# Softmax denominators spread by DMA and normalised on GpSimd, and row maxima from 64-row products of two heads side by side

## The chip, the cores and the metric

The kernel runs on one NeuronCore of a Trainium2 chip. The metric is the device time of one execution in microseconds, and of several runs the median counts. Besides it there is one profiled execution, whose trace tells what every engine did; its rows are what the prediction is made from. The engines are TensorE (PE, its weight loads PEld), VectorE (DVE), ScalarE (ACT), GpSimd (POOL) and SyncE (SP), which here only issues transfers.

## The reference

A batch of 16 sequences of 512 tokens with 256 features is normalised, then goes through an attention block with low-rank projections and, beside it, through a mixture of 8 experts with a balanced assignment. Cut to what the change touches (16 heads of 64 features, `s` = 512):

```python
mu = jnp.mean(x, axis=-1, keepdims=True)
var = jnp.mean((x - mu) ** 2, axis=-1, keepdims=True)
h = (x - mu) * jax.lax.rsqrt(var + LN_EPS) * ln_scale + ln_bias
c_q, c_kv = h @ w_down_q.T, h @ w_down_kv.T
q, k = rope(c_q @ w_up_q.T), rope(c_kv @ w_up_k.T)      # per head
v = c_kv @ w_up_v.T
scores = jnp.einsum('bhqd,bhkd->bhqk', q, k) * scale
attn = jax.nn.softmax(scores, axis=-1)
out = jnp.einsum('bhqk,bhkd->bhqd', attn, v)
out = out.transpose(0, 2, 1, 3).reshape(b, s, H * DH) @ w_out.T + residual
# and at the end: x + attention(xn) + experts(xn), xn = layernorm(x)
```

## The kernel before

**Stages.** A load of constants, the layer norm stage (four groups of four sequences: statistics, the doubly normalised rows z, the base rows that both blocks' residuals add to, and the expert scores), the attention stage over 16 sequences, and the expert stage. The layer norm stage writes z and base side by side as 1 MB a sequence to a scratch in HBM (`rows_scratch`). SyncE reloads a slot of x for the next group only when z (VectorE) and base (ScalarE, L204) of that slot have been computed (L95 to L100).

**Attention.** The 16 heads go in 8 pairs, one pair after the other (the code counts them from p = 0, so the fifth pair is p = 4); each engine has its own written-out order for one pair `p` (`body`), and semaphores tie them. A loop of 7 turns runs two sequences a turn (even and odd), and the last two sequences stand behind it. Numbers are kept to more than the fast format's precision by splitting them: a value in high and low halves (`kA` has k's high half for a head in that head's 64 rows and the low half in the other 64; `qC` has q's high half in both; `kB` and `qD` the rest). Products of such halves are the matrix products with 128 rows.

**What is done for pair g.** TensorE projects k and q two pairs ahead into the bank `xb` (L485 to L487); VectorE multiplies by the rotation tables (`rotate`, L940); SyncE moves the second product across neighbouring partitions (`cross`, L417, L418); GpSimd adds (`sum_k` L1056, `sum_q` L1050); ScalarE rounds to the high halves (`rounded`, L727, L730); VectorE and GpSimd take the low halves (`k_rest` L924, `q_rest` L929 and L1043); SyncE copies the high halves to the other 64 rows (`stack`, L431, L432). One pair ahead, the row maxima of the scores are found: four times `maxima` (L546), each with two products of 128 rows into `mb`, and `reduce` (L933) on VectorE between one and the next, since `mb` is one buffer. The maxima are transposed (L551), copied (L718) and put by DMA into the row 64 of `qD` (L438), so that `scores` (L564, L565) come out with the maximum subtracted. ScalarE exponentiates (L737). The value products are `times_v` (L575), the denominators come from a product with ones (`denominators`, L587), which gives every sum 32 times over in `xb`.

**Denominators.** VectorE transposes them in blocks (`den_rows`, L948), TensorE merges the two half sums of each head (`den_merged`, L594), VectorE takes the reciprocals (L952), transposes them back (L954) and multiplies the output by them (`normalise`, L961). The next pair's `times_v` waits for that product (`o_done`). After the eighth pair `out_pair` (L615) multiplies all eight outputs by the output weights.

**Orders for one pair.** TensorE: maxima 0, projection of k, scores 0, maxima 1, scores 1, projection of q, scores 2, maxima 2, merge, scores 3, (z transposes at p = 4, latents at p = 5), routing total, maxima 3, value products 0 to 2, transposition of the maxima, denominators, value product 3. VectorE: first routing steps, den_rows, k_rest of head 1 (next pair), red0, rotate k, red1, rotate q, reciprocals, normalise, red2, routing total, q_rest, red3, k_rest of head 0 (pair after next), second routing steps. The routing steps are a search for each expert's tokens, a few small operations a pair, in the first 14 sequences, none of them in the last two pairs of an odd sequence. GpSimd: q_rest, sum_k, sum_q, and in the last two sequences scatters of the routing result (L1063). SyncE: stack of head 0, maxima to `qD`, stack of head 1, cross k, cross q.

## Time and profile before

| | |
|---|---|
| median of 3 runs | 3257.4 us (3252.59 to 3260.29) |
| profiled execution | 3254.68 us, its span 3252.8 us |
| TensorE busy | 2807.8 us, 86% |
| VectorE busy | 2105.6 us, 65% |
| ScalarE busy | 1174.9 us, 36% |
| GpSimd busy | 871.4 us, 27% |
| mean granted TensorE clock | 0.914 of full speed |
| constants and layer norm | 0 to 140 us |
| attention | 140 to about 2829 us |
| experts | from about 2829 us |

Busy time is what instructions took on an engine; matrix products overlap, so the start of the next one tells more than a duration. In the rows further down a number in brackets is the time an engine stood still ahead of an instruction, with the instruction that released it; "issue" is time with no such cause in the profile.

### The profile page before, as it was taken

The numbers are of one execution on the slowest core, as the hardware profiler recorded it, in microseconds if no ns is written. First come the engines' busy times: TensorE is split into PE (matmuls) and PEld (weight loads), VectorE is DVE, ScalarE is ACT, GpSimd is POOL, SyncE is SP. The second block draws the span as 40 slices with busy tenths as digits, with TensorE's granted clock in tenths as the row PEclk, the third lists the DMA queues.
The fourth block names the chain that finished last, engine by engine and source line by source line (L and its number), as shares of the span: only waits on it lengthen the run. The fifth ranks groups of instructions, "written<-read, shape, count | busy, mean of one in ns | idle before, by whom it ended". The sixth has DMA issues, their size and how long they took to land. (4 is left out here: it accounts for less than half of the span.)

```text
span 3252.8 us, 43436 instructions
## 1 busy us (share of the span) xinstructions
PE 2807.8 (86%) x12978; PEld 1713.7 (53%) x12978; DVE 2105.6 (65%) x3174; ACT 1174.9 (36%) x1575; POOL 871.4 (27%) x657
## 2 busy tenths in 40 slices
PE   3579988998889888988898889888988887599998
PEld 1244545554545455545454545454545453388887
DVE  4468675867586758675867586758675545256665
ACT  3434343434343434343434343434343322133332
POOL 2122221212121212121213121312132433234433
PEclk8779999999999999999999999999999888799999
DMA  6322221222122212222222222222223322232431
GB/s 221 141 65 69 59 69 56 68 59 67 57 69 59 66 57 69 59 66 58 68 59 66 60 66 60 65 60 66 62 62 59 55 50 49 60 117 92 126 114 39
DMA packets 161957, 234.92 MB, mean 72 GB/s; under 512 B 34096, under 2 KB 79152, under 8 KB 161712
## 3 DMA queue, kind: packets, MB, share of 16 engines
q1 hardware_dynamic: 151344, 206.80, 22.2%
q0 software_dynamic: 10368, 25.21, 2.4%
q8 instruction: 110, 1.80, 0.2%
q14 instruction: 135, 1.11, 0.1%
HBM read 63.59 MB, written 33.59 MB: 30 GB/s over the span
## 5 line engine op out<-in xcount | busy, mean ns | idle before, releaser
L737 ACT ACTIVATE at_probs<-at_ring 128x1024 f32<-128x1024 f32 x512 | 525.4, 1026 | 777.9 <-PE at_ring L565 777.8
L933 DVE TENSOR_REDUCE at_mx<-at_maxima 128x2 f32<-128x1024 f32 x512 | 624.0, 1219 | 166.0 <-PE at_maxima L546 161.7
L575 PE MATMUL at_out<-at_probs,at_V 128*64 128x512 f32 x2048 | 624.9, 742 | 0.8 <-DVE at_oT L961 0.8
L546 PE MATMUL at_maxima<-at_kA,at_qC 128*128 128x512 f32 x1024 | 374.5, 449 | 210.7 <-DVE at_mx L933 171.7
L1056 POOL TENSOR_TENSOR at_kr<-at_rot,at_crossed 128x512 f32<-128x512 f32 x128 | 164.2, 1283 | 1308.1 <-DMA at_crossed<-at_rot 1308.1
L564 PE MATMUL at_ring<-at_qC,at_kA 128*128 128x512 f32 x1024 | 437.6, 427 | 27.1 <-issue 27.1
L565 PE MATMUL at_ring<-at_qD,at_kB 65*128 65x512 f32 x1024 | 423.6, 414 | 0.0
L546 PEld LDWEIGHTS at_maxima<-at_kA,at_qC 128*128 128x128 f32 x1024 | 181.0, 200 | 365.9 <-DVE at_mx L933 204.2
L575 PEld LDWEIGHTS at_out<-at_probs,at_V 128*64 128x64 f32 x2048 | 153.3, 166 | 396.4 <-issue 388.2
L940 DVE TENSOR_TENSOR at_rot<-at_mixed,at_turns 128x1024 f32<-128x1024 f32 x256 | 313.5, 1225 | 56.8 <-PE at_mixed L487 42.7
L924 DVE TENSOR_TENSOR at_kA<-at_kr,at_kA 64x512 fp32r<-64x512 f32 x256 | 204.8, 800 | 195.3 <-ACT at_kA L730 187.8
L727 ACT CAST at_qC<-at_qr 64x512 fp32r<-64x512 f32 x256 | 157.7, 616 | 417.3 <-POOL at_qr L1050 414.2
L1050 POOL TENSOR_TENSOR at_qr<-at_rot,at_crossed 128x512 f32<-128x512 f32 x128 | 162.0, 1266 | 346.2 <-DVE at_qD L929 295.3
L587 PE MATMUL at_mixed<-at_probs,ones 128*32 128x512 f32 x2048 | 246.2, 598 | 9.2 <-DVE at_rt_work L857 9.2
L564 PEld LDWEIGHTS at_ring<-at_qC,at_kA 128*128 128x128 f32 x1024 | 207.7, 203 | 77.3 <-issue 32.2
L1043 POOL TENSOR_TENSOR at_qD<-at_qr,at_qC 64x512 fp32r<-64x512 f32 x128 | 212.1, 1657 | 107.7 <-ACT at_kA L730 107.5
L565 PEld LDWEIGHTS at_ring<-at_qD,at_kB 65*128 65x128 f32 x1024 | 207.7, 203 | 43.4
L615 PE MATMUL at_maxima<-at_wo,at_oT 128*128 128x256 f32 x1024 | 228.9, 382 | 0.0
L615 PEld LDWEIGHTS at_maxima<-at_wo,at_oT 128*128 128x128 f32 x1024 | 192.0, 190 | 37.8 <-issue 13.0
L1274 PE MATMUL ff_ps_o<-ff_w,ff_hh 128*128 128x256 f32 x1536 | 201.8, 283 | 9.3 <-DVE ff_hh L1365 9.3
L1274 PEld LDWEIGHTS ff_ps_o<-ff_w,ff_hh 128*128 128x128 f32 x1536 | 197.5, 188 | 20.5 <-DVE ff_hh L1365 12.0
L948 DVE STREAM_TRANSPOSE at_rec<-at_mixed 128x512 f32<-128x512 f32 x128 | 91.8, 717 | 136.9 <-PE at_mixed L587 124.7
(163 smaller groups left out, 3479.4 us busy)
## 6 DMA issues: line engine op xcount, KB each, us to landing
at_crossed<-at_rot SPq DMA_DIRECT2D x512, 128.0 KB, 2.0
at_qC<-at_qC SPq DMA_DIRECT2D x256, 128.0 KB, 2.2
at_kB<-at_kA SPq DMA_DIRECT2D x256, 128.0 KB, 2.4
rows_scratch<-ln_zb SPq DMA_DIRECT2D x16, 1024.0 KB, 8.5
at_zr<-rows_scratch SPq DMA_DIRECT2D x32, 512.0 KB, 3.5
ff_raw<-in_w SPq DMA_DIRECT2D x16, 1024.0 KB, 8.0
ln_x<-in_x SPq DMA_DIRECT2D x16, 512.0 KB, 3.8
rows_scratch<-at_zr SPq DMA_DIRECT2D x16, 512.0 KB, 3.3
```

The lines of the kernel that those rows point to most:

```text
L546: last = T.matmul(mb[:, i], qC[:, par, head, q * P:(q + 1) * P], kA[:, par, head], start=True, stop=True)
L564: T.matmul(slot[:, head], kA[:, par, head, keys], qC[:, par, head], start=True, stop=False)
L565: last = T.matmul(slot[:, head], kB[0:DH + 1, par, head, keys], qD[0:DH + 1, par, head], start=False, stop=True)
L575: last = T.matmul(po[head * DH:(head + 1) * DH], V[:, kt, h * DH:(h + 1) * DH], probs[:, p % 2, kt, head], start=(kt == 0), stop=(kt == TQ ...
L587: last = T.matmul(xb[r:r + 32], t["ones"][:, 0:32], probs[:, p % 2, 2 * half + j, head], start=(half == 0), stop=(half == TQ // 2 - 1))
L615: last = T.matmul(mb[:, q // 2, (q % 2) * D:(q % 2 + 1) * D], oT[:, p, q * P:(q + 1) * P], wo[:, p], start=(p == 0 and q % 2 == 0), stop=( ...
L737: A.activation(probs[:, p % 2, kt], ring[ring_local(b, "S", p, kt) % 2][:], ACT.Exp, scale=SCALE).then_inc(ring_read, 1)
L924: V_.tensor_tensor(kA[o, par, head], kr[s], kA[s, par, head].bitcast(F32), ALU.subtract).then_inc(alo_ready, 1)
L933: V_.tensor_reduce(mx[:, 2 * j:2 * j + 2], mb[:], AX.X, ALU.max, negate=True).then_inc(m_read, 1)
L940: V_.tensor_tensor(rot[:, 0 if what == "q" else 1], xb[:].unsqueeze(1).broadcast_to([P, 2, S]), turns[:], ALU.mult).then_inc(x_read, 1)
L1043: G.tensor_tensor(qD[0:DH, p % 2, 0], qr[0:DH], qC[0:DH, p % 2, 0].bitcast(F32), ALU.subtract).then_inc(qlo_ready, 1)
L1274: last = T.matmul(acc(q), xx, ww, start=(f == 0 and m == 0 and q % 2 == 0), stop=(f == NF - 1 and m == 2), skip_group_check=True)
```

## The change

The layer norm stage stores z alone. The base rows are computed where they are used: the row factors stay in `base_rows`, attention loads x instead of the base, and ScalarE applies the factors at p = 6 (`residual`). The product with ones still gives the denominators, but ScalarE copies them and the unnormalised output to SBUF; SyncE gathers the four sum rows into 128 partitions by 4 columns (four transfers), VectorE adds the two halves and takes the reciprocals (two operations on 8 elements a partition), SyncE writes them to HBM as two rows and reads them back spread over 128 partitions, and GpSimd multiplies the output. `times_v` of the next pair waits for the copy and not for the product. The row maxima use the high halves alone: a product of 64 rows for each head, head 0 in rows 0 to 63 and head 1 in rows 64 to 127, into the two banks of `mb`; they wait for the rounded halves and no longer for the stacking transfers or `k_rest`, which the scores wait for now. Some of the routing's work tiles share their space.

```diff
-        zb = sb("ln_zb", [P, GB, TQ, 2 * D])
+        zb = sb("ln_zb", [P, GB, TQ, D])
...
-                    sp.wait_ge(sem["base_ready"], GB * i + k + 1)
-                    sp.sem_inc(sem["passed"], 1)
...
-                    sp.dma_start(t["rows_by_seq"][GB * i + k], zb[:, k]).then_inc(sem[f"stored{k}"], 16)
+                    sp.dma_start(t["rows_by_seq"][GB * i + k][:, :, 0:D], zb[:, k]).then_inc(sem[f"stored{k}"], 16)
...
+                nc.vector.tensor_copy(t["base_rows"][:, :, bass.ds(GB * TQ * i, GB * TQ)],
+                                      rows[:, 1:3].rearrange("p w g t -> p w (g t)")).then_inc(sem["base_ready"], 1)
...
-                act.wait_ge(sem["rows_ready"], i + 1)
-                for j in range(GB + 1):
-                    if j < GB:
-                        act.wait_ge(sem[f"stored{j}"], 16 * i + 16)
-                        for q in range(TQ):
-                            last = nc.scalar.activation(zb[:, j, q, D:2 * D], x[:, j, q], ACT.Identity,
-                                                        bias=rows[:, 2, j, q:q + 1], scale=rows[:, 1, j, q:q + 1])
...
+            def gather_sums(xs, g, p):
+
+                sp.wait_ge(rec_ready, g + REC0)
+                sp.sem_inc(reload, 1)
+                sp.wait_ge(x_read, x_at(xs, ("den", p)) + 1)
+                sp.sem_inc(reload, 1)
+                for r in range(4):
+                    sp.dma_start(den_col[:, r], den[32 * r:32 * r + 1].rearrange("o (p c) -> o p c", c=QC)).then_inc(den_gathered, 16)
+
+            def rows_of_reciprocals(g):
+
+                sp.wait_ge(rec_loaded, 16 * g + 16 * REC0)
+                sp.sem_inc(reload, 1)
+                sp.wait_ge(rec_ready, g + 1 + REC0)
+                sp.sem_inc(reload, 1)
+                sp.dma_start(t["rec_rows"].rearrange("h (p c) -> p h c", c=QC), rec_col[:]).then_inc(rec_row, 16)
+
+            def spread_reciprocals(g):
+
+                sp.wait_ge(o_done, g + O0)
+                sp.sem_inc(reload, 1)
+                sp.wait_ge(rec_row, 16 * (g + 1) + 16 * REC0)
+                sp.sem_inc(reload, 1)
+                sp.dma_start(rec[:], t["rec_rows"].unsqueeze(1).broadcast_to([2, DH, S])).then_inc(rec_loaded, 16)
+
             def body(i, odd, last_two):
...
+                    if p:
+                        gather_sums(xs, g - 1, p - 1)
                     if not last or p + 2 < PAIRS:
-                        for what in ("k", "q"):
-                            cross(x_at(xs, (what, p + 2)), what, g + 2)
+                        cross(x_at(xs, ("k", p + 2)), "k", g + 2)
+                    if p:
+                        rows_of_reciprocals(g - 1)
+                    if not last or p + 2 < PAIRS:
+                        cross(x_at(xs, ("q", p + 2)), "q", g + 2)
+                    if p:
+                        spread_reciprocals(g - 1)
...
-                        sp.dma_start(zr[:], t["rows_by_seq"][b][:, :, D:2 * D]).then_inc(res_loaded, 16)
+                        sp.dma_start(zr[:], t["x"][b].rearrange("(t p) d -> p t d", p=P)).then_inc(res_loaded, 16)
+                g = PAIRS * b + PAIRS - 1
+                gather_sums(xs, g, PAIRS - 1)
+                rows_of_reciprocals(g)
+                spread_reciprocals(g)
...
-                if j % 2 == 0:
-                    pe.wait_ge(alo_ready, 2 * g + head + 1)
-                    pe.wait_ge(q_stacked[head], 16 * (g + 1))
-                for i in range(2):
-                    q = 2 * (j % 2) + i
-                    last = T.matmul(mb[:, i], qC[:, par, head, q * P:(q + 1) * P], kA[:, par, head], start=True, stop=True)
+                if j == 0:
+                    pe.wait_ge(hi_ready, 2 * g + 2)
+                for head in range(2):
+                    s = slice(head * DH, (head + 1) * DH)
+                    last = T.matmul(mb[:, head], qC[s, par, head, j * P:(j + 1) * P], kA[s, par, head], start=True, stop=True)
                 last.then_inc(m_full, 1)
...
                     pe.wait_ge(m_rows, 16 * (g + 1))
                     pe.wait_ge(qlo_ready, 2 * g + 2)
+                    pe.wait_ge(alo_ready, 2 * g + 2)
                     for head in range(2):
+                        pe.wait_ge(q_stacked[head], 16 * (g + 1))
                         pe.wait_ge(k_stacked[head], 16 * (g + 1))
...
-                    pe.wait_ge(o_done, g + O0)
+                    pe.wait_ge(o_copied, g + O0)
...
-            def den_merged(xs, p):
-
-                pe.wait_ge(x_read, x_at(xs, ("sum", p)))
-                T.matmul(xb[:, 0:S // 32], t["merge"][:], rec[:, ::32], start=True, stop=True).then_inc(x_full, 1)
...
+            def residual(b):
+                act.wait_ge(base_taken, b + 1)
+                act.wait_ge(res_loaded, 16 * b + 16)
+                for q in range(TQ):
+                    last = A.activation(zr[:, q], zr[:, q], ACT.Identity, bias=base[:, 1, q:q + 1], scale=base[:, 0, q:q + 1])
+                last.then_inc(base_ready, 1)
...
+            def sums_copied(xs, g, p):
+                act.wait_ge(x_full, x_at(xs, ("den", p)) + 1)
+                act.wait_ge(den_gathered, 64 * g + 64 * REC0)
+                A.copy(den[:], xb[:]).then_inc(x_read, 1)
+
+            def out_copied(b, g, p):
+                act.wait_ge(pv_full, g + 1 + PV0)
+                if p == 0:
+                    act.wait_ge(out_full, b + OUT0)
+                A.copy(oT[:, p], po[:]).then_inc(o_copied, 1)
 
...
+                    if p == 6:
+                        residual(b)
                     if p == 5 and not last:
                         latent(b + 1, ring_at(b, "c"), x_at(xs, ("q", PAIRS - 1)) + 1)
+                    sums_copied(xs, g, p)
+                    out_copied(b, g, p)
...
-                V_.tensor_reduce(mx[:, 2 * j:2 * j + 2], mb[:], AX.X, ALU.max, negate=True).then_inc(m_read, 1)
+                V_.tensor_reduce(mx[:, j::TQ], mb[:], AX.X, ALU.max, negate=True).then_inc(m_read, 1)
...
-            def den_rows(xs, g, p):
-                dve.wait_ge(x_full, x_at(xs, ("den", p)) + 1)
-
-
-                dve.wait_ge(o_done, g + O0)
-                V_.transpose(rec[:], xb[:]).then_inc(x_read, 1)
-
-            def reciprocals(xs, g, p):
-                dve.wait_ge(x_full, x_at(xs, ("sum", p)) + 1)
-                V_.reciprocal(rec_col[:], xb[:, 0:S // 32]).then_inc(x_read, 1)
-                dve.wait_ge(x_read, x_at(xs, ("sum", p)) + 1)
-                V_.transpose(rec[:], rec_col[:].unsqueeze(2).broadcast_to([P, S // 32, 32])).then_inc(rec_step, 1)
-
-            def normalise(b, last, g, p):
-                dve.wait_ge(rec_step, g + 1)
-                dve.wait_ge(pv_full, g + 1 + PV0)
-                if p == 0:
-                    dve.wait_ge(out_full, b + OUT0)
-                V_.tensor_tensor(oT[:, p], po[:], rec[:], ALU.mult).then_inc(o_done, 1)
+            def reciprocals(g):
+                dve.wait_ge(den_gathered, 64 * (g + 1) + 64 * REC0)
+                V_.tensor_tensor(den_sum[:], den_col[:, 0::2], den_col[:, 1::2], ALU.add).then_inc(den_summed, 1)
+                dve.wait_ge(den_summed, g + 1)
+                dve.wait_ge(rec_row, 16 * g + 16 * REC0)
+                V_.reciprocal(rec_col[:], den_sum[:]).then_inc(rec_ready, 1)
...
-                        reciprocals(xs, g - 1, p - 1)
-                        normalise(b, last, g - 1, p - 1)
+                        reciprocals(g - 1)
...
+            def normalise(g, p):
+                pool.wait_ge(rec_loaded, 16 * (g + 1) + 16 * REC0)
+                pool.wait_ge(o_copied, g + 1 + O0)
+                G.tensor_tensor(oT[:, p], oT[:, p], rec[:], ALU.mult).then_inc(o_done, 1)
...
+                    if p:
+                        normalise(g - 1, p - 1)
```

## Rows read from the trace of the kernel before

**Rows 1.** The page, part 1: busy time of each engine, its share, instructions

```profile
PE 2807.8 (86%) x12978; PEld 1713.7 (53%) x12978; DVE 2105.6 (65%) x3174; ACT 1174.9 (36%) x1575; POOL 871.4 (27%) x657
```

**Rows 2.** Stretches: us, busy PE, PEld, DVE, ACT, POOL, clock, DMA share, GB/s

```profile
0.00:140.00 140.00, 68.97 (x256) 31.88 (x256) 66.78 (x232) 58.92 (x100) 31.30 (x45) 0.84 0.59 207
140.00:2829.00 2689.00, 2356.33 (x10290) 1337.18 (x10290) 1788.78 (x2606) 985.76 (x1296) 681.15 (x480) 0.91 0.22 61
```

**Rows 3.** Waits from 200 to 2780 us: in total, times, longest

```profile
PE at_maxima L546 <- DVE at_mx L933: 165.6, 111, 1.9
```

**Rows 4.** Time line of TensorE, one pair: start, duration, instruction, [idle before]

```profile
1038.17 0.74 PE L546 MATMUL at_maxima<-at_kA,at_qC 128*128 128x512 f32 x2
...
1045.22 0.28 PE L602 MATMUL at_mixed<-at_rt_cnt,ones 128*128 128x7 f32 x2
1047.30 0.73 PE L546 MATMUL at_maxima<-at_kA,at_qC 128*128 128x512 f32 x2 [1.80 <-DVE at_mx L933]
1047.96 4.49 PE L575 MATMUL at_out<-at_probs,at_V 128*64 128x512 f32 x12
...
1052.59 1.92 PE L587 MATMUL at_mixed<-at_probs,ones 128*32 128x512 f32 x16
1054.44 1.08 PE L575 MATMUL at_out<-at_probs,at_V 128*64 128x512 f32 x4
1055.45 0.73 PE L546 MATMUL at_maxima<-at_kA,at_qC 128*128 128x512 f32 x2
```

**Rows 5.** Time line of TensorE in two other pairs, second and fifth

```profile
1028.69 1.22 PE L546 MATMUL at_maxima<-at_kA,at_qC 128*128 128x512 f32 x2 [1.81 <-DVE at_mx L933]
1029.84 5.34 PE L575 MATMUL at_out<-at_probs,at_V 128*64 128x512 f32 x12
...
1082.19 0.73 PE L546 MATMUL at_maxima<-at_kA,at_qC 128*128 128x512 f32 x2 [0.93 <-DVE at_mx L933]
1082.85 2.79 PE L575 MATMUL at_out<-at_probs,at_V 128*64 128x512 f32 x12
```

**Rows 6.** Time line of VectorE, the pair of rows 4

```profile
1038.95 1.23 DVE L933 TENSOR_REDUCE at_mx<-at_maxima 128x2 f32<-128x1024 f32 x1 [0.22 <-PE at_maxima L546]
...
1042.68 1.23 DVE L940 TENSOR_TENSOR at_rot<-at_mixed,at_turns 128x1024 f32<-128x1024 f32 x1
...
1046.04 1.21 DVE L933 TENSOR_REDUCE at_mx<-at_maxima 128x2 f32<-128x1024 f32 x1
...
1050.68 0.69 DVE L924 TENSOR_TENSOR at_kA<-at_kr,at_kA 64x512 fp32r<-64x512 f32 x1 [1.38 <-ACT at_kA L730]
...
1054.58 0.72 DVE L948 STREAM_TRANSPOSE at_rec<-at_mixed 128x512 f32<-128x512 f32 x1 [0.56 <-PE at_mixed L587]
...
1056.22 1.23 DVE L933 TENSOR_REDUCE at_mx<-at_maxima 128x2 f32<-128x1024 f32 x1 [0.20 <-PE at_maxima L546]
```

**Rows 7.** Time lines of SyncE's queue and of GpSimd, the same pair

```profile
1044.59 0.59 SPq L418 DMA_DIRECT2D at_crossed<-at_rot  x1
...
1048.21 1.27 POOL L1050 TENSOR_TENSOR at_qr<-at_rot,at_crossed 128x512 f32<-128x512 f32 x1 [2.55 <-DVE at_qD L929]
```

**Rows 8.** Time lines of VectorE and GpSimd, sixth pair, where they meet

```profile
1107.42 2.51 DVE L924 TENSOR_TENSOR at_kA<-at_kr,at_kA 64x512 fp32r<-64x512 f32 x1
...
1107.03 2.35 POOL L1038 TENSOR_TENSOR at_cl<-at_h,at_cl 128x1024 fp32r<-128x1024 f32 x1 [5.96 <-ACT at_cl L711]
```

**Rows 9.** Time line of TensorE at a sequence's end: output products

```profile
1150.43 8.88 PE L615 MATMUL at_maxima<-at_wo,at_oT 128*128 128x256 f32 x40
```

**Rows 10.** Waits of SyncE's queue: in total, times, longest

```profile
SPq L98 <- ACT ln_zb L204: 29.6, 15, 3.2
```

**Rows 11.** DMA issues: line engine operation, count, KB each, us to landing

```profile
at_crossed<-at_rot SPq DMA_DIRECT2D x512, 128.0 KB, 2.0
...
at_zr<-rows_scratch SPq DMA_DIRECT2D x32, 512.0 KB, 3.5
...
ff_idx<-order_scratch SPq DMA_DIRECT2D x8, 4.0 KB, 2.1
```

112 lines of the change are left out of this document (56 added, 56 removed).

## The prediction

> **What bounds the kernel now.** I read the page first, then the stretches, then the waits, then the time line of one pair of heads on every engine. TensorE is busy for 86% of the span and no other engine comes near [rows 1]. By stage, attention takes 2689 of 3253 us at a granted clock of 0.91, and what is ahead of it, constants and layer norm, 140 us at 59% DMA [rows 2]. A mean of 0.91 between the two levels of 2.4 and 1.2 GHz is 18% of the stage at the lower one, so about 240 us of it are lost to the clock. The waits name what TensorE waits for most: 111 times, 166 us in all, for VectorE's maxima reduction [rows 3].
>
> One pair shows both losses [rows 4]. TensorE works without a gap from 1038.17 to 1045.5, stands still for 1.80 us before the fourth maxima product, and then runs the twelve value products at half clock: 4.49 us, where 2.79 are enough elsewhere [rows 5]. The next pair begins at 1055.45: a period of 17.28 us, of which 1.80 are the gap and 1.70 the lower clock, and 13.8 are work at 2.4 GHz. A gap of 0.93 us is not followed by the lower clock (the 2.79 us); the 1.81 us gap of the second pair of a sequence is, and there the twelve take 5.34 us [rows 5].
>
> Why TensorE waits stands in VectorE's rows [rows 6]: the rotation of q starts at 1042.68 and ends at 1043.91, but the third reduction starts only at 1046.04. The 2.13 us between hold the denominators' reciprocal, transposition and the normalising product. VectorE's own period is also 17.27 us, red0 at 1038.95 to red0 at 1056.22. So two loops of nearly one length lie side by side, and shortening one makes the other the bound. That is what decides this change.
>
> **The change, part by part.**
> *VectorE, removed.* From the 2.13 us go all but two operations on 8 elements a partition, for which the short routing operations are the nearest rows. I take 0.45 us for the two with their waits (0.3 to 0.7): 1.7 us saved ahead of the third reduction. The transposition of the denominators, 0.72 us, and the 0.56 us wait for TensorE ahead of it also go, 1.3 us between the routing steps and the next k_rest [rows 6].
> *TensorE, removed.* Two small merging products of 16 columns, of no account while it waits.
> *TensorE, maxima.* Four times a pair two 128-row products become two 64-row products on different halves of the array, writing different banks. Two full ones took 0.66 us with a wait ahead [rows 4]. Narrow products do run side by side here: twelve that use half the array's columns take 2.79 us, 0.23 each, and sixteen of the same length that use a quarter take 1.92, 0.12 each [rows 4, 5]. If halves of the rows do the same, 0.23 us is saved each time, 0.9 a pair. The other end is that nothing runs together and each change of shape adds what it adds now: four value instructions begin at 1054.44 and what follows starts 1.01 us later, 0.08 above a third of the twelve's 2.79, so at most 0.2 us each time is lost, 0.8 a pair. I take zero, with both ends in the range; in the pairs that wait anyway neither end shows.
> The Trainium skill, "TensorEngine Tiling (Array Packing)", section Tiling Modes, says that changing the tiling mode drains the engine. By that rule the saving of these products is given back at their two borders, by the bare speed-up it is 0.9 us a pair; the rows just read have a small price at such a border.
> *ScalarE, added.* Copies of the denominators and of the output, 512 elements a partition each, by the transposition of the same tile some 0.7 us apiece [rows 6], at the end of each pair. It is 36% busy [rows 1] and waits for TensorE there, so this is hidden, except in the seventh pair, where four residual operations of half that length (in proportion 1.4 us, to 2) stand ahead of the denominator copy and TensorE's next projection waits about 1 us for it.
> *DMA and SyncE, added.* Six issues a pair; four gather the sums after the pair's end and have some 5 us until they are needed. Two matter. The row of reciprocals is put between the two k crossings and the two q crossings on SyncE's queue, and waits for VectorE's reciprocal, itself behind the q rotation. The second half of the q crossing was issued at 1044.59 and landed 2.0 us later, at 1046.6 [rows 7, 11]; now 0.3 us for the reciprocal and 0.6 for the issue ahead come first: 1047.5. GpSimd's q sum began at 1048.21, gated by VectorE's q_rest [rows 7]; q_rest comes 1.7 us earlier, the crossing 0.9 later, so the sum begins at about 1047.6. Of the 1.7 us only 0.6 arrive at the k_rest that waits for this sum through ScalarE: 1050.1 instead of 1050.68.
> *GpSimd, added.* The product of 128x512, by the q sum's row 1.27 us. The reciprocals' row lands about 1046.7 (4 KB in small pieces took 2.1 us, 512 KB took 3.5 [rows 11]), the broadcast of 256 KB about 2.5 to 3.3 us behind its issue, and the product runs from 1049.4 to 1050.7 or a little later. There VectorE meets it: k_rest, issued 0.39 us after a long GpSimd operation, took 2.51 us, ending 0.55 after GpSimd did [rows 8]. So k_rest starts not at 1050.1 but near 1050.7, and with GpSimd's own q_rest behind it the routing steps end 0.3 us later than they would.
> The Trainium skill, "GPSIMD Engine Reference", section Key points, says that GpSimd shares its SBUF interfaces with VectorE operations that have two SBUF inputs. By that rule the product moved to GpSimd still costs VectorE time; without it this loop would be some 0.6 to 0.9 us shorter.
>
> **The new loop.** From red0 at 1038.95: k_rest at 1050.7, where it was; the stretch to the next k_rest, 3.90 us to the transposition [rows 6], less the 0.56 wait, and no transposition, plus 0.3: 1054.3; red0 at 1055.05. That is 16.1 us, 1.2 below now. TensorE would be done at 13.8, so its gap doesn't go: it moves from the fourth maxima product to the second, which waits for red0, and is about 2.0 us long. Both gaps of 1.8 us shown [rows 4, 5] were followed by the lower clock. Now what follows the gap is scores and the q projection, which VectorE's q rotation waits for, so the lower clock lengthens the loop: 2.5 us lie between red0's end at 1040.18 and the rotation's start at 1042.68 [rows 6], and at half speed for about half of them that is 1.3 us more. Loop: 17.4 us, against 17.27. In pairs with routing steps the change gives nothing back.
>
> What is gained is where VectorE has less to do. The second pair of each sequence has no reciprocals ahead of it: 1.81 us of gap and 2.55 of clock (5.34 less 2.79) [rows 5], 4.4 us. The seventh pair, and in odd sequences the eighth, have no routing, or other waits ahead: 3.5 us (1.80 + 1.70), the eighth 1 us less for the residual. Against these stands a slow fifth pair that has none now, 1.5 us. 4.4 + 3.5 + 2.5/2 - 1.5 - 0.6 for the others is 7 us a sequence, 14 sequences: 100 us. Of the last two, which route nothing but scatter through GpSimd, I expect no gain, since more transfers queue there.
>
> **Ends of the sequence.** The last pair's denominators now pass copy, four gathers, reciprocal, row, broadcast and product: 0.8 for the copy, 4.1 for the gathers (four issues of 0.5 and 2.1 to landing), 0.5, 2.2 for the row, 2.6 for the broadcast and 1.3, 11.5 us. Five of eight output products took 8.88 us [rows 9], so seven take 12.4, plus 1.0 for the last value product: 13.4. Hidden, by 1.9 us.
>
> **Layer norm stage.** The reload of x waited 15 times, 30 us, for ScalarE's base rows [rows 10], which are gone: 2 us in each of the three groups that follow one another, 6 us, is the one end. The other is the traffic: 16 stores lose 0.5 MB each, 8 MB, which at the stage's 207 GB/s [rows 2] are 39 us, had they all been waited for. Loads wait for neither once they are issued earlier, and the four stores that end the stage lose 2 MB, 10 us. I take 17 us, both together.
>
> Sum against the profiled execution, 3254.7 us: 3254.7 - 100 - 17 = 3138. The median shown is 2.7 us above it, so **3140 us**.
>
> **Rivals.**
> *No lower clock behind the moved gap.* For it: gaps of 0.93 us have none, and if the GpSimd product or the crossing comes a little sooner the gap is below 1.5 us. The loop is 15.4 to 16.1, 1.2 to 1.9 below now, in some 6 x 14 = 84 pairs, and the fifth pair isn't slow: 110 to 180 us more, 2960 to 3030. Chance 0.27.
> *TensorE bound.* Crossing and product both out of VectorE's way, period 13.9: 3.4 us in 112 pairs, about 380 us, 2860. Against it: the chain of rows 6 and 7. Chance 0.07.
> *The halves don't run side by side.* The change then doesn't do what it says; 0.8 us in the some 40 pairs that TensorE bounds, 35 us: 3175. Chance 0.12.
> *Slower: small pieces.* Five transfers a pair are in pieces of 16 bytes, and the q crossing queues behind one of them. If that one holds the DMA queue for d more, every routed and unrouted pair is d longer, 112 d. At d = 1.1 us the gain is used up; at 2 us it is 3250 + 100 = 3350, and the sequence's end no longer hides its chain. For it: nothing in the trace sends such pieces in the pair loop; against it 4 KB in small pieces lands in 2.1 us [rows 11]. Chance 0.12.
> The forecast itself 0.42.
>
> **Chances.** A measurement of this kernel can tell about 0.2% from no change. Faster 0.85, within 0.2% 0.03, slower 0.12. The range of 8 in 10 reaches from the first rival to just above the time of now: 2970 to 3260.
>
> **What would show it.** In the profile after: the 1.8 us gap gone before the fourth maxima product, and one of about 2 us before the second; the lower clock now behind that; GpSimd's product ending at or after the ScalarE casts, and k_rest stretched beside it; periods near 17.4 us with routing and 14 to 15 without; two 64-row products starting together. It is wrong if the new gap stays below 1.5 us, if the reciprocals' transfer delays the crossing by over 1 us, or if the output products wait for the last product.

## The result, and the profile after

The changed kernel takes **3469.96 us**, median of 4 runs (3456.96 to 3483.86), against 3258.76 (3252.59 to 3260.29) on the same chip: a ratio of 1.0653, 95% interval 1.0604 to 1.0701. It is slower by 211 us, where 3140 was forecast. The profiled execution has a span of 3475.0 us.

The page, part 1, which answers to [rows 1], and then the stretches that answer to [rows 2] (columns as there):

```profile
PE 2868.7 (83%) x12722; PEld 1687.6 (49%) x12722; DVE 1838.9 (53%) x2938; ACT 1304.0 (38%) x1831; POOL 995.0 (29%) x785
```

```profile
0.00:125.00 125.00, 65.62 (x256) 31.66 (x256) 67.68 (x242) 28.29 (x36) 31.35 (x45) 0.86 0.51 166
125.00:3047.00 2922.00, 2419.42 (x10034) 1310.41 (x10034) 1520.28 (x2360) 1145.39 (x1616) 803.80 (x608) 0.86 0.25 67
```

VectorE has 267 us less to do, ScalarE and GpSimd 129 and 124 us more. No engine but TensorE is busy for more than 53% of the span, yet attention takes 2922 us, 233 more, and its granted clock fell from 0.91 to 0.86. By the start of the transposition of the maxima, which comes once a pair, the inner sequences (all but the first and the last two) take 172.7 us each where they took 162.0, the last two together 420 us where they took 351. Layer norm won: the first transposition starts at 170.1 us, 17.7 earlier.

The waits from 200 to 3000 us (in total, times, longest):

```profile
POOL at_oT L1094 <- DMA at_rec<-rec_scratch: 749.6, 126, 18.7
...
PE at_ring L599 <- DMA at_qD<-at_mrows: 95.5, 50, 7.1
PE at_maxima L579 <- ACT at_kA L756: 81.3, 27, 9.2
PE at_maxima L645 <- POOL at_oT L1094: 64.0, 15, 12.1
PE at_maxima L579 <- DVE at_mx L981: 55.4, 72, 3.2
```

The wait that the change went for did shrink, 166 us [rows 3] to 55. GpSimd, though, waits 126 times, 750 us in all, for the spread of the reciprocals, 6 us each time. One pair on SyncE's queue, VectorE, GpSimd and TensorE shows what that does:

```profile
1057.45 0.20 DVE L996 RECIPROCAL at_rec_col<-at_den_sum 128x8 f32<-128x8 f32 x1
...
1057.75 0.38 SPq L454 DMA_DIRECT2D rec_scratch<-at_rec_col  x1
...
1060.20 0.59 SPq L462 DMA_DIRECT2D at_rec<-rec_scratch  x1
...
1065.89 0.47 SPq L429 DMA_DIRECT2D at_qC<-at_qC  x1
...
1067.60 1.26 POOL L1094 TENSOR_TENSOR at_oT<-at_oT,at_rec 128x512 f32<-128x512 f32 x1 [5.28 <-DMA at_rec<-rec_scratch]
...
1068.82 1.29 POOL L1076 TENSOR_TENSOR at_qD<-at_qr,at_qC 64x512 fp32r<-64x512 f32 x1
```

```profile
1066.07 0.40 PE L521 MATMUL at_mixed<-at_cl,at_wk 128*128 128x512 f32 x1
1068.97 0.50 PE L599 MATMUL at_ring<-at_qC,at_kA 128*128 128x512 f32 x1 [2.51 <-DMA at_qD<-at_mrows]
```

From issue to the product's start 7.4 us pass. Queued behind the product on GpSimd stand the remainder of the next pair's queries (L1076) and the rotation sums; queued behind the spread on the DMA engines stand the stacking transfers and the row of maxima, for which TensorE's next scores wait 2.5 us. The DMA issues between 1000 and 2000 us (KB each, median us to landing) show the second of these in numbers:

```profile
at_crossed<-at_rot SPq DMA_DIRECT2D x186, 128.0 KB, 2.0
...
at_qC<-at_qC SPq DMA_DIRECT2D x92, 128.0 KB, 2.8
at_kB<-at_kA SPq DMA_DIRECT2D x92, 128.0 KB, 2.9
...
at_den_col<-at_den SPq DMA_DIRECT2D x185, 2.0 KB, 2.1
at_zr<-in_x SPq DMA_DIRECT2D x5, 512.0 KB, 8.8
```

In the kernel before, the same view gives 2.2 and 2.4 us for the two stacking transfers; the rotation's crossings, which the prediction watched, kept their 2.0.

### The profile page after: what moved, and what is told of

It reads as the page before. It is cut to its first block and busy times, and to the rows that moved or that the text cites. A ratio compares the mean times of both kernels' runs of the same rounds, so it can differ in the third digit from the quotient of the medians.

```text
span 3475.0 us, 44928 instructions
## 1 busy us (share of the span) xinstructions
PE 2868.7 (83%) x12722; PEld 1687.6 (49%) x12722; DVE 1838.9 (53%) x2938; ACT 1304.0 (38%) x1831; POOL 995.0 (29%) x785
## 5 line engine op out<-in xcount | busy, mean ns | idle before, releaser
L599 PE MATMUL at_ring<-at_qC,at_kA 128*128 128x512 f32 x1024 | 527.5, 515 | 130.8 <-DMA at_qD<-at_mrows 95.5
L610 PE MATMUL at_out<-at_probs,at_V 128*64 128x512 f32 x2048 | 517.3, 628 | 0.0
L600 PE MATMUL at_ring<-at_qD,at_kB 65*128 65x512 f32 x1024 | 487.0, 476 | 0.0
L579 PE MATMUL at_maxima<-at_kA,at_qC 64*128 64x512 f32 x1024 | 284.4, 551 | 146.3 <-ACT at_kA L756 81.3
L1094 POOL TENSOR_TENSOR at_oT<-at_oT,at_rec 128x512 f32<-128x512 f32 x128 | 165.8, 1295 | 782.0 <-DMA at_rec<-rec_scratch 782.0
L599 PEld LDWEIGHTS at_ring<-at_qC,at_kA 128*128 128x128 f32 x1024 | 241.0, 235 | 285.7 <-issue 134.4
L579 PEld LDWEIGHTS at_maxima<-at_kA,at_qC 64*128 64x128 f32 x1024 | 105.4, 202 | 387.7 <-issue 221.2
L610 PEld LDWEIGHTS at_out<-at_probs,at_V 128*64 128x64 f32 x2048 | 128.7, 140 | 299.6 <-issue 265.2
L600 PEld LDWEIGHTS at_ring<-at_qD,at_kB 65*128 65x128 f32 x1024 | 244.6, 239 | 45.2
L1315 PEld LDWEIGHTS ff_ps_o<-ff_w,ff_hh 128*128 128x128 f32 x1536 | 197.5, 188 | 20.0 <-DVE ff_hh L1406 11.5
L791 ACT COPY at_V<-at_ring 128x1024 f32<-128x1024 f32 x64 | 65.0, 1015 | 342.0 <-PE at_ring L521 342.0
```

The costliest lines, as they stand in the source:

```text
L579: last = T.matmul(mb[:, head], qC[s, par, head, j * P:(j + 1) * P], kA[s, par, head], start=True, stop=True)
L599: T.matmul(slot[:, head], kA[:, par, head, keys], qC[:, par, head], start=True, stop=False)
L600: last = T.matmul(slot[:, head], kB[0:DH + 1, par, head, keys], qD[0:DH + 1, par, head], start=False, stop=True)
L610: last = T.matmul(po[head * DH:(head + 1) * DH], V[:, kt, h * DH:(h + 1) * DH], probs[:, p % 2, kt, head], start=(kt == 0), stop=(kt == TQ ...
L1094: G.tensor_tensor(oT[:, p], oT[:, p], rec[:], ALU.mult).then_inc(o_done, 1)
L1315: last = T.matmul(acc(q), xx, ww, start=(f == 0 and m == 0 and q % 2 == 0), stop=(f == NF - 1 and m == 2), skip_group_check=True)
```

## The experiments

Each kernel is compared with the kernel before, run beside it on the same chip; the ratio is given with its 95% interval. Differences within a batch are of the medians; across batches they are of the ratios, times 3257 us. The batches are e1 to e4, e5 to e8, e9 to e12, e13 to e15 and e16 to e18. In the code, three dots stand for lines left out. First the parts by themselves.

**e1: the maxima part alone, on the kernel before.**

```diff
...
-                    pe.wait_ge(alo_ready, 2 * g + head + 1)
-                    pe.wait_ge(q_stacked[head], 16 * (g + 1))
...
-                    last = T.matmul(mb[:, i], qC[:, par, head, q * P:(q + 1) * P], kA[:, par, head], start=True, stop=True)
+                if j == 0:
+                    pe.wait_ge(hi_ready, 2 * g + 2)
+                for head in range(2):
+                    s = slice(head * DH, (head + 1) * DH)
+                    last = T.matmul(mb[:, head], qC[s, par, head, j * P:(j + 1) * P], kA[s, par, head], start=True, stop=True)
...
```

> The kernel before with one part of the change: row maxima from 64-row products of the high halves, two heads side by side, waiting for the rounded halves and no longer for the stacking transfers and k_rest. Theory A (the broadcast of the reciprocals from two rows of HBM is what costs, the maxima part is harmless): TensorE loses its waits for the stacking transfers (about 39 us in all) and a few tenths of a us a pair, VectorE's loop is as it was, so 3220 to 3250 us. Rival B (the 64-row products and their changes of shape are what makes the changed kernel slow): above 3350 us.

Measured: 3317.84 us, ratio 1.0199 (1.0156 to 1.0243). Neither theory had it: this part, priced at nothing, costs 67 us alone.

**e2: e1 with the residual's base rows** (kept as scale and bias; the residual made in attention).

```diff
...
+                    if p == 6:
+                        residual(b)
...
```

> The kernel before with the maxima part and the base part (layer norm stores z alone, ScalarE makes the base rows at p = 6), the denominators as before. It is the changed kernel without the denominators' way through DMA and GpSimd. Theory A: all of the loss is in the denominators, so this gains the 17.7 us that the layer norm stage gained plus the first experiment's gain: 3200 to 3235 us, faster than before. Rival B: above 3350 us.

Measured: 3307.52 us, 1.0161 (1.0120 to 1.0201), outside both theories. The base rows won 10 us beside e1, with intervals that overlap.

**e5: the base rows alone, on the kernel before.**

```diff
...
-                        sp.dma_start(zr[:], t["rows_by_seq"][b][:, :, D:2 * D]).then_inc(res_loaded, 16)
+                        sp.dma_start(zr[:], t["x"][b].rearrange("(t p) d -> p t d", p=P)).then_inc(res_loaded, 16)
...
```

> The kernel before with one part of the change alone: the layer norm's base rows are kept as scale and bias and the residual is made in the attention stage by ScalarE at the seventh pair. In the changed kernel this took 17.7 us off the layer norm stage (first transposition of maxima at 170.1 us instead of 187.9), and between the runs of the maxima alone and of maxima with this part it was worth 10 us in all. Theory A, the 17.7 us stand and the attention stage gives some back: 3228 to 3248 us. Rival B, the 512 KB of x read in the sixth pair and four ScalarE instructions at the seventh cost as much as the start wins: 3250 to 3270 us.

Measured: 3229.06 us, 0.9925 (0.9901 to 0.9949), as theory A had it. This part is good by itself; its first transposition of maxima comes at 168.8 us instead of 187.8, and four of the inner sequences take 157 us instead of 160.4.

**e4: the change with the 128-row maxima of before.**

```diff
...
-                    last = T.matmul(mb[:, head], qC[s, par, head, j * P:(j + 1) * P], kA[s, par, head], start=True, stop=True)
...
+                    last = T.matmul(mb[:, i], qC[:, par, head, q * P:(q + 1) * P], kA[:, par, head], start=True, stop=True)
...
```

> The changed kernel with the old maxima part put back (128-row products, waiting for the stacking transfers and k_rest). Theory A: the denominators' part is the loss, and since stacking transfers now land about 1 us later and the maxima wait for them again, it is the same or worse than the changed kernel: 3470 to 3560 us. Rival B: back near 3260 us.

Measured: 3436.29 us, 1.0591 (1.0538 to 1.0643), below theory A's range and far above rival B. So the denominators by DMA are what makes the change slow. Its waits of TensorE:

```profile
PE at_maxima L580 <- DMA at_qC<-at_qC: 342.1, 102, 15.1
PE at_maxima L644 <- POOL at_oT L1093: 89.1, 17, 23.3
PE at_maxima L580 <- DVE at_mx L980: 67.4, 114, 1.9
```

Full maxima products need the stacked queries, and TensorE waits 342 us for this transfer. The half products need it only at the scores. The 64-row part costs 20 us here (e4 against the change, with intervals that overlap) and 67 us in e1; that the wait it avoids makes the difference is argued from this row, not shown.

**e3: the change, the spread reading 128 different rows.**

```diff
-                sp.dma_start(rec[:], t["rec_rows"].unsqueeze(1).broadcast_to([2, DH, S])).then_inc(rec_loaded, 16)
+                sp.dma_start(rec[:], t["x"][0].rearrange("(p u) d -> p (u d)", u=2)[0:P]).then_inc(rec_loaded, 16)
```

> The changed kernel, but the transfer that spreads the reciprocals reads 128 different rows of 2 KB of the input x instead of two rows 64 times each: same bytes, same number of pieces, same waits, so the multiplier is not the reciprocal. Theory A (reading the same 4 KB of HBM 64 times over is slow, 7.3 us from issue to landing in the profile, and holds up what is queued behind): landing falls to about 3 us, the maxima row no longer lands late, the last output product waits no more, and the time falls to about 3130 to 3250 us. Rival C (the five transfers in pieces of 16 bytes hold the queue) and rival D (SyncE stands in order behind the wait for the reciprocals' row): time stays at 3440 to 3480 us and the landing stays at 7 us or the waits stay where they are.

Measured: 3281.76 us, 1.0106 (1.0063 to 1.0150), 178 us less than the change and 32 above theory A's range, with the same bytes, the same waits and the same place on the queue. What it leaves out is the normalisation: the output is multiplied by rows of x, so it is a kernel for the time alone, as are e6, e8 and e17, whose spreads read x too. Its spread lands after:

```profile
DMA to landing us min/median/max: 2.5/2.8/12.2
```

**e6: e3 with the 128-row maxima.**

> The changed kernel with the spread reading 128 different rows of x instead of the two rows of reciprocals (so the multiplier is not the reciprocal) and the 128-row products for the maxima of before. Theory A, the maxima part costs here what it cost in the two other pairs of runs (34 us and 67 us): 3282 less that, 3215 to 3250 us, which would make the denominators by DMA, without the two shared rows, worth 0 to 30 us against the kernel before. Rival B, the maxima part costs only where the product on GpSimd comes late: 3275 to 3290 us.

Measured: 3178.40 us, 0.9767 (0.9739 to 0.9794), below theory A's range; the 64-row products cost 110 us here (e3 against e6). This is the denominators' part as the prediction had it, with the spread landing in 2.8 us, beside the base rows, and it is faster, though without the normalisation. Its stretch of attention, and what TensorE waits for in it:

```profile
125.00:2800.00 2675.00, 2258.53 (x10260) 1330.27 (x10261) 1573.75 (x2397) 1165.38 (x1636) 851.08 (x631) 0.94 0.29 77
```

```profile
PE at_maxima L580 <- DVE at_mx L980: 155.9, 146, 10.5
PE at_maxima L580 <- DMA at_qC<-at_qC: 69.1, 70, 4.0
PE at_maxima L644 <- POOL at_oT L1093: 23.1, 4, 16.6
```

The inner sequences take 153.9 us each (162.0 before), the last two 378 together (351).

**What makes the spread late: e7, e8, e9.** I took it for the 64 reads of each of two rows. e7 spreads from two rows in SBUF, e8 reads 16 rows 8 times each, e9 copies the reciprocals 8 times within HBM first and has the 128-row maxima.

```diff
...
+                for h in range(2):
+                    sp.dma_start(rec[DH * h + 1:DH * h + DH], rec[DH * h:DH * h + 1].unsqueeze(1).broadcast_to([1, DH - 1, S])).then_inc(rec_loaded, 16)
...
```

```diff
+                sp.dma_start(rec[:], t["x"][0].rearrange("(p u) d -> p (u d)", u=2)[0:16].unsqueeze(1).broadcast_to([16, 8, S])).then_inc(rec_loaded, 16)
```

```diff
+                sp.dma_start(t["rec_many"], t["rec_rows"].unsqueeze(1).broadcast_to([2, 8, S])).then_inc(rec_many, 16)
...
+                sp.dma_start(rec[:], t["rec_many"].rearrange("h n s -> (h n) s").unsqueeze(1).broadcast_to([16, 8, S])).then_inc(rec_loaded, 16)
```

> The changed kernel complete, but the reciprocals are written as two rows into SBUF (partitions 0 and 64 of the tile that the product reads) and spread from there to the 63 partitions behind each. Theory A, the late landing (7.4 us from issue to the product's start, against 2.9 with 128 different rows) is due to 64 reads each of the same two rows in HBM: landing 2.5 to 3.5 us and 3270 to 3310 us. Rival B, any source that is read 64 times is slow, in SBUF as in HBM: landing 6 to 8 us and 3430 to 3500 us.

> The changed kernel, with the spread reading 16 rows of x, each 8 times (the multiplier is not the reciprocal). With 64 reads of one row the product started 7.4 us after the issue, with one read of each row the landing was 2.9 us. Theory A, the reads of one row follow each other and the time grows with their number: 2.9 + 7/63 of 4.5 is 3.4 us, and 3285 to 3310 us. Rival B, what counts is that few places of HBM serve 256 KB, so that 16 rows are still slow: landing 5 us or more and 3370 to 3450 us.

> The changed kernel with the 128-row products for the maxima of before, and the two rows of reciprocals copied 8 times within HBM before they are spread, so that each row is read 8 times and not 64. The output is complete. With 128 different rows in place of the reciprocals this form took 3178 us; 8 reads of a row land in 3.3 us instead of 2.8, and the copy puts about 2.1 us (the landing of a transfer of a few KB) ahead of them: the product some 2.6 us later than there, 2 us earlier than with 64 reads. Theory A, the landing time is what cost the time: 3185 to 3260 us. Rival B, only the full 2.8 us keep the product out of the way of the rotations behind it: 3350 to 3440 us.

Measured: e7 3844.43 us, 1.1793 (1.1752 to 1.1834), slower than either theory; in one pair the product starts 10.2 us after the first of the two issues (992.03, 1002.18). e8 3293.03 us, 1.0121 (1.0078 to 1.0164), landing 3.3 us, both as theory A had them, a theory that e16 then overturned. e9 3301.98 us, 1.0115 (1.0076 to 1.0153), between its theories: SyncE's queue shows the copy issued at 1007.72 and the spread, which waits for it, at 1010.72, so that the product gained only about 1 us.

**e13, e14, e15: the product one pair later.** All move GpSimd's product one pair later in its order, behind the remainder of the next pair's queries but still ahead of the rotation sums, and all but e15 have the 128-row maxima; e13 keeps the change's transfer (first diff alone), e14 has the eight copies and issues the spread one pair later too, e15 is e14 with the 64-row products.

```diff
+                    if p > 1:
+                        normalise(g - 2, p - 2)
                     if ahead:
                         sum_k(g + 2)
                         sum_q(g + 2)
-                    if p:
-                        normalise(g - 1, p - 1)
...
```

```diff
...
+                    if p > 1:
+                        spread_reciprocals(g - 2)
                     if p:
-                        spread_reciprocals(g - 1)
+                        copy_reciprocals(g - 1)
...
```

> The changed kernel with the 128-row maxima of before, and GpSimd's product with the reciprocals moved one pair later, behind the rest of the next pair's queries; the spread still reads each row 64 times at its old place. With the product at its place this form took 3436 us. Theory A, the rotation sums behind the waiting product were what cost the time: 3200 to 3300 us. Rival B, the transfer itself holds the queues in front of the stacking, the row of maxima and the rotations (landings 2.9 instead of 2.3 us): 3380 to 3440 us.

> The run before it in this batch, but with eight copies in HBM, and the spread issued one pair later too, when the copy has long landed, so that SyncE's queue waits for no copy. The output is complete. With 128 different rows and no copy this form took 3178 us; the end of each sequence now has the copy and two products in its chain, 3 to 5 us more for 16 ends. Theory A: 3190 to 3260 us. Rival B, the transfers hold the queues whatever they read: 3290 us or more, as with the copies in line (3302 us).

> The run before it in this batch with the 64-row products of the change. Among 128-row products each step took 0.17 us longer, four steps a pair and 128 pairs: at most 87 us; on the kernel before it was 60 to 67, with 128 different rows 104. Theory A (switches of the form, wherever TensorE is the bound): 60 to 105 us above the run before it. Rival B (only with late transfers): within 30 us of it.

Measured: e13 3381.33 us, 1.0397 (1.0338 to 1.0457), against 1.0591 at the old place: the later place gives back 63 us of the 268 that lie between e4 and e6. TensorE's wait for the stacked queries stays, and GpSimd still waits for the spread, 427 us in all where it was 800 in e4:

```profile
POOL at_oT L1093 <- DMA at_rec<-rec_scratch: 427.0, 88, 21.4
PE at_maxima L580 <- DMA at_qC<-at_qC: 320.7, 107, 14.7
```

So e13 doesn't take the late product out of the way, it moves it behind one operation, and how the 268 us divide between the waiting product and the transfers behind the spread stays open. e14 3250.96 us, 0.9995 (0.9977 to 1.0013), no different from before. e15 3365.89 us, 1.0328 (1.0299 to 1.0357): with the faster spread the 64-row form costs 115 us, 10 above theory A's range.

**e16, e17, e18: reads of one row, or the number of engines?** Every fast spread had 16 or 128 as its outermost dimension, the slow one had 2. e16 keeps the 64 reads and makes it 64, e17 keeps the 2 and reads 128 different rows, both with 128-row maxima; e18 is the whole change with e16's line.

```diff
...
-                sp.dma_start(rec[:], t["rec_rows"].unsqueeze(1).broadcast_to([2, DH, S])).then_inc(rec_loaded, 16)
+                for h in range(2):
+                    sp.dma_start(rec[DH * h:DH * h + DH], t["rec_rows"][h:h + 1].broadcast_to([DH, S])).then_inc(rec_loaded, 16)
...
```

```diff
+                sp.dma_start(rec[:], t["x"][0].rearrange("(a r u) d -> a r (u d)", a=4, u=2)[0::2]).then_inc(rec_loaded, 16)
```

> The changed kernel with the 128-row maxima of before; the spread is two transfers, one a head, each from one row read 64 times to 64 partitions. The output is complete. With the one transfer, whose outermost dimension is 2, this form took 3436 us; with 128 different rows 3178 us. The Trainium skill, DMA: Bandwidth & Descriptors, section Why a DMA increments its semaphore by 16 and not by 1, says that a transfer is split over as many engines, up to 16, as divide its outermost dimension. Theory D (the number of engines): landing 2.8 to 3.5 us, 3170 to 3205 us. Theory H (many reads of the same row): landing 7 us, 3400 to 3450 us.

> The changed kernel with the 128-row maxima of before; the spread reads 128 different rows of x, in two groups of 64 that lie apart, so that the outermost dimension is 2 as in the change (the multiplier is not the reciprocal). Theory D (the number of engines): the product some 7 us after the issue, 3410 to 3450 us. Theory H (many reads of the same row): landing 2.8 us, 3165 to 3195 us.

> The whole changed kernel, but the spread as two transfers, one a head. With 128 different rows it took 3282 us, with the one transfer 3470 us. Theory D (the number of engines): 3270 to 3305 us, about 100 us above the run with the 128-row maxima in this batch. Theory H (many reads of the same row): 3450 to 3480 us.

Measured: e16 **3223.76 us**, 0.9923 (0.9894 to 0.9953); e17 3491.96 us, 1.0757 (1.0723 to 1.0791); e18 3291.97 us, 1.0108 (1.0077 to 1.0139), as theory D had it. The shape of the access decides, not the rows. The landing in e16, and the issue and the product in e17:

```profile
DMA to landing us min/median/max: 2.8/2.9/16.8
```

```profile
1006.61 0.63 SPq L462 DMA_DIRECT2D at_rec<-in_x  x1
...
1014.46 1.27 POOL L1093 TENSOR_TENSOR at_oT<-at_oT,at_rec 128x512 f32<-128x512 f32 x1 [3.11 <-DMA at_rec<-in_x]
```

From the (first) issue to the product's start the median of all 128 pairs is 8.2 us in e17, 7.8 in e4, 3.5 in e16 and 2.9 in e6. How many of the 16 DMA engines work on a spread shows in stretches in which nothing else moves, in the change, e17, e3 and e16 (columns as in [rows 2]; the last two are the DMA share and GB/s):

```profile
1061.75:1064.50 2.75, 2.75 (x21) 0.70 (x21) 0.92 (x4) 2.13 (x5) 0.56 (x1) 1.00 0.13 51
```

```profile
1009.75:1013.50 3.75, 3.24 (x24) 1.14 (x17) 0.91 (x3) 2.09 (x5) 1.27 (x1) 1.00 0.13 49
```

```profile
1017.00:1018.25 1.25, 1.25 (x9) 0.24 (x9) 0.00 (x0) 0.00 (x0) 0.00 (x0) 1.00 0.82 210
```

```profile
1004.50:1005.50 1.00, 1.00 (x7) 0.17 (x3) 0.00 (x0) 0.02 (x1) 0.95 (x1) 1.00 0.67 203
```

A share of 0.13 is two engines of 16, 0.82 is thirteen. e17 is slower than theory D's range, and 54 us slower than e4; why was not tried. e16 is 19 us above theory D's range and 51 above e6: it has two issues of 0.59 us where e6 has one of 0.35, and it reads one row 64 times; these two were not told apart. The stacking transfers of the queries land in 2.2 us in e16 and e6, in 3.9 in e17.

**Why the 64-row form costs time: e10, e11, e12.** On the kernel before, shape and order apart, with the waits for both halves left at the maxima: e10 has 64 rows in the old order (both products of a step on one head's 64 rows), e11 128 rows in the new order, e12 64 rows in the new order.

```diff
-                    last = T.matmul(mb[:, i], qC[:, par, head, q * P:(q + 1) * P], kA[:, par, head], start=True, stop=True)
+                    s = slice(head * DH, (head + 1) * DH)
+                    last = T.matmul(mb[:, i], qC[s, par, head, q * P:(q + 1) * P], kA[s, par, head], start=True, stop=True)
```

```diff
...
+                if j == 0:
+                    pe.wait_ge(alo_ready, 2 * g + 2)
+                    for head in range(2):
+                        pe.wait_ge(q_stacked[head], 16 * (g + 1))
+                for head in range(2):
+                    s = slice(0, P)
+                    last = T.matmul(mb[:, head], qC[s, par, head, j * P:(j + 1) * P], kA[s, par, head], start=True, stop=True)
...
```

> The kernel before, its maxima products cut to the 64 rows of the rounded halves, order and waits as before (the two products of a step are of the same head and the same 64 rows). The maxima part alone had cost 60 to 67 us. Theory A, the 64-row form itself costs it (switches between the two forms, and a lower clock behind them): 3300 to 3330 us. Rival B, it came from the order or the waits: 3250 to 3265 us.

> The kernel before with the order of the change: each of the four steps takes one quarter of the queries for both heads, with the 128-row products of before and the waits for both heads' halves at the first step. Theory A (the 64-row form costs the time): 3250 to 3275 us, the small excess because the first step now waits for the second head too. Rival B (the order costs it): 3300 to 3330 us.

> The same as the run before it in this batch, waits included, with 64-row products whose two heads can run side by side: it differs from the maxima part of the change only in that the waits for the remainders and the stacked halves stay at the maxima. Theory A (the form costs the time): 3310 to 3340 us, 45 to 65 us above the 128-row products in the same order. Rival B (it was the moved waits): within 10 us of the 128-row products in the same order.

Measured: e10 3417.83 us, 1.0468 (1.0439 to 1.0498); e11 3518.05 us, 1.0778 (1.0746 to 1.0809); e12 3634.91 us, 1.1130 (1.1094 to 1.1166). All three are slower than either of their theories. Both mechanisms are there, the form and the order with its waits. The form costs 152 us in the old order and 117 in the new; the new order with its waits 252. What saves e1, which differs from e12 in the waits alone, is that they moved away from the maxima: 303 us. The time line of TensorE around one step, in the kernel before, in e10 and in e1:

```profile
1040.15 0.39 PE L565 MATMUL at_ring<-at_qD,at_kB 65*128 65x512 f32 x1
1040.38 0.63 PE L546 MATMUL at_maxima<-at_kA,at_qC 128*128 128x512 f32 x2
1040.85 0.39 PE L564 MATMUL at_ring<-at_qC,at_kA 128*128 128x512 f32 x1
1041.08 0.40 PE L565 MATMUL at_ring<-at_qD,at_kB 65*128 65x512 f32 x1
```

```profile
1044.98 0.39 PE L566 MATMUL at_ring<-at_qD,at_kB 65*128 65x512 f32 x1
1045.30 0.73 PE L547 MATMUL at_maxima<-at_kA,at_qC 64*128 64x512 f32 x2
1045.96 0.50 PE L565 MATMUL at_ring<-at_qC,at_kA 128*128 128x512 f32 x1
1046.29 0.40 PE L566 MATMUL at_ring<-at_qD,at_kB 65*128 65x512 f32 x1
```

```profile
1052.21 0.40 PE L566 MATMUL at_ring<-at_qD,at_kB 65*128 65x512 f32 x1
1052.54 0.51 PE L545 MATMUL at_maxima<-at_kA,at_qC 64*128 64x512 f32 x2
1052.97 0.50 PE L565 MATMUL at_ring<-at_qC,at_kA 128*128 128x512 f32 x1
1053.31 0.40 PE L566 MATMUL at_ring<-at_qD,at_kB 65*128 65x512 f32 x1
```

From the product ahead of the step to the second behind it 0.93, 1.31 and 1.10 us pass. These are also the medians of the 143 such steps in each trace (0.94, 1.33 and 1.10). Among 128-row products each starts 0.23 to 0.24 us after the one ahead of it. In e10 all four starts of a step are some 0.33 us apart: the start behind each change of form comes 0.10 us later, and so does the one after that, 0.20 a change and 0.39 a step. In e1 the two narrow products start together, within 0.003 us, and what follows starts 0.43 us behind them. So they do run side by side, which saves the whole 0.23 us of a product, and the two changes of form cost 0.40: the step is 0.17 us longer. 0.17 us, four times a pair, 128 pairs: 87 us, if nothing hid it. In e10 most pairs are longer (18.0, 19.4, 16.4 and 18.4 us, third to sixth, where 17.3, 17.3, 15.9 and 17.4 stood). In e1 these four are hidden (17.1, 17.1, 16.0, 17.7), and the 67 us come at a few places: the first two of even sequences (40.8 + 24.0 for 37.9 + 20.0), the seventh of odd ones (24.6 for 21.7), the last two sequences (367 for 351). Such steps of 3 to 7 us are more than four borders; the clock is also lower, 0.888 against 0.914, as in e15 against e14 (0.889, 0.932). How the borders lead to it was not told apart. The Trainium skill, "TensorEngine Tiling (Array Packing)", section Tiling Modes, has TensorE drain at a change of mode; the trace agrees that a change costs time, 0.20 us each.

## Why the prediction was wrong, point by point

- **The spread, the failed step.** "The broadcast of 256 KB about 2.5 to 3.3 us behind its issue" was taken from the bytes [rows 11], and no row of a transfer of this shape stood behind it. It took 7.4. With another shape and the same bytes it takes 2.8 to 2.9 (e3, e6, e16), so the size was right for a transfer that is split over all engines, and the shape [2, 64, 512] was not looked at. It is worth 178 us in the whole change (e18), 218 with the 128-row maxima (e4 to e16). "DMA: Bandwidth & Descriptors" of the Trainium skill, section Why a DMA increments its semaphore by 16 and not by 1, says that a transfer runs on as many engines, up to 16, as divide the outermost dimension of both its sides; that of the source is 2 here. The trace agrees: the DMA share during the spread is 0.13 (two of 16) in the change and in e17, 0.82 in e3. 256 KB at the 51 GB/s measured there are 5.1 us, at 210 GB/s 1.2; the rest of the 7.4 us is the time to the first byte and the sharing with the transfers behind, of which these rows don't tell the parts.
- **Who pays for it.** The prediction let a late product push GpSimd and VectorE. GpSimd's wait for the spread is there, 750 us in all. That the stacking transfers and the row of maxima come to stand behind the spread on the same engines stood nowhere in it, though it asked this of the small pieces: the stacking transfers land in 2.8 and 2.9 us instead of 2.2 and 2.4, and TensorE waits 95 us for the row of maxima. How much of the loss each makes wasn't told apart (e13).
- **The maxima at no cost: wrong.** The loss of up to 0.2 us a step was right in size (0.17) by luck: the prediction got it from products that don't run together and a change of form at 0.08 us, and they do run together, with 0.20 at each change. It is hidden in the pairs that wait, as said (e1's third to sixth). But the forecast took zero for the whole, the rival 35 us; it came as 67 (e1), 68 (e16 to e18), 110 (e6 to e3) and 115 us (e14 to e15), with more of the lower clock.
- **VectorE's loop: the size right, its mechanism only in part.** Without the two faults (e6, no normalisation) an inner sequence takes 8.1 us less, 1.0 of it by the base rows (e5); the prediction said 7. Where VectorE has less to do it was right: the second pair fell from 20.2 to 15.3 us on average (said: 4.4 less), the seventh from 21.7 to 18.3 (3.5), the eighth from 17.2 to 15.6 (2.5 in odd sequences). But the long gap moved to the second product, with the lower clock behind it, did not form: it is above 1.5 us in 19 pairs of 127, where the gap before the fourth was in 81 before. TensorE waits 146 times for the reductions, 1.07 us each, and the clock in attention is 0.94. By the prediction's own sign that step is wrong. That was the first rival's mechanism, without its gain: the pairs of about 17.2 us now lie anywhere between 14.7 and 21.8, and the sixth takes 18.8 on average. That the sum comes so near to 7 is luck in part. The product on GpSimd does stretch VectorE's k_rest: in e6 the 111 that overlap it take 0.97 us (median), the other 145 0.69.
- **The last two sequences: wrong.** No gain was expected, a loss came: 351 to 378 us in e6, 371 in e16, 420 in the change. Why was not tried.
- **The end of the sequence: wrong by the same step.** The chain of 11.5 us was to be hidden with 1.9 to spare. With the spread 4.8 us longer it isn't: the output products wait 15 times, 64 us. With the faster spread of e6 they wait only 4 times, 23 us.
- **Layer norm: right in size**, 17 us said, 17.7 measured; the whole part alone wins 27 us (e5). How much of it is the wait that is gone and how much the traffic was not told apart.
- **The lower clock behind waits: right in kind.** Attention's clock is 0.86 in the change, 0.91 before, 0.94 in e6.
- **The slower rival** had 3350 (measured were 3470) and the place (a transfer that holds the queue), but not the transfer: the 16-byte pieces ahead of the q crossing left its 2.0 us as they were.

**The better versions.** Two kernels with the full output beat the kernel before: the base rows alone (e5, 0.9925) and the change with one transfer a head and the 128-row maxima (e16, 0.9923). They can't be told from each other, and e16 contains e5: the denominators by DMA, which were to bring 100 us, bring nothing in a kernel with the whole output. In the profiled runs e16 wins in the inner sequences (157.3 us, e5 161.0) and loses in the last two (371, 355) and behind them.

## What to carry to other kernels

Before a transfer is priced by its bytes, look at its outermost dimension, on both sides: here 16, 64 and 128 were fast and 2 was slow. A broadcast can be split so that it is a multiple of 16, one transfer a row if need be. A slow transfer can be paid for by who waits for it and by whatever stands behind it on the same engines; the second showed in the landing times of other transfers. A change of the matrix product's form is paid at both borders, so narrow products should stand together, not one step at a time among full ones; no run here tried that.

## What the runs showed of the hardware that was not expected

- 256 KB into 128 partitions, with an outermost dimension of 2: 7.4 to 7.9 us from issue to the product's start in the pairs shown, with 13% of the DMA engines' time busy and 51 GB/s, whether two rows are read or 128. Landings with other shapes: 2.8 us with 128, 3.3 with 16, 2.9 for each half with 64.
- Two 64-row products on different halves of the array start together; on the same half the second starts 0.33 us later. Each change between 64 and 128 rows delays the next start and the one after it by 0.10 us, 0.20 in all, so one such pair among full products takes 0.17 us longer than two 128-row products.
- A spread from one SBUF partition to 63 others, two of them, takes 10.2 us to the product. It isn't for want of engines: while only these two run, 46% of the engines' time is busy, and yet they move 27 GB/s, half of what the change's spread moves with 13%. That the one partition that is read holds them up is likely, not shown.

```profile
995.75:997.25 1.50, 1.50 (x14) 0.24 (x6) 1.22 (x5) 1.45 (x4) 0.00 (x0) 1.00 0.46 27
```
